# Eight routed experts computed for their own tokens only, in blocks of 128 rows gathered through DRAM, instead of for all 512 tokens

### What does this kernel compute?

```python
x = x + slot_attention(layernorm(x), ctx)      # 3 iterations
x = x + head_attention(layernorm(x))           # 16 heads
x = x + ffn(layernorm(x))

def _expert(xf, w1, w3, w2):                   # [512,256], [512,256], [256,512]
    return jax.nn.silu(xf @ w1) * (xf @ w3) @ w2
def ffn(xf):                                   # xf: 512 x 512
    logits = xf @ router_w + router_b          # 8 columns
    topk_vals, topk_idx = jax.lax.top_k(logits, 2)
    sparse = full_like(logits, -inf).at[arange(T)[:, None], topk_idx].set(topk_vals)
    gates = jax.nn.softmax(sparse, axis=-1)    # 0 for six experts of eight
    routed = jax.vmap(_expert, in_axes=(None, 0, 0, 0))(xf, routed_w1, routed_w3, routed_w2)
    shared = jax.vmap(_expert, in_axes=(None, 0, 0, 0))(xf, shared_w1, shared_w3, shared_w2)
    return jnp.einsum('etd,te->td', routed, gates) + shared.sum(axis=0)
```

### What does the change do?

The shared experts run as 8 blocks (expert, 128 tokens) and the routed ones as 15 blocks of 128 rows. 1,024 pairs of row and expert, with each expert's rows filled up to a multiple of 128, take at most 15 blocks. The routing gives each pair a row in a DRAM scratch (`xg_scratch`), POOL scatters the normalised rows there as f16 halves (8 indirect transfers of 128 rows), and SP's transposing loads bring each block back with the features on partitions. In every block the tokens are now stationary and w1 and w3 move together (512 columns); the hidden values come out with tokens on partitions and are turned by two transposes. Which expert owns a block is read into a register of TensorE, and the weights' addresses come from it. All eight routed experts' halves stay in SBUF (`wall`), six chunks of 512 columns for each, made in place of the raw words by ACT (high) and DVE (low), six chunks behind each of the first eight blocks. The routed outputs are stored to DRAM block by block (ACT's queue), gathered row by row (8 indirect transfers by POOL) and summed with their gates by DVE. The scratch is cleared in the projection stage by SP's queue.

In the diff "..." stands for lines left out; the functions before stand above.

```diff
 MAGIC = 1597463007.0
+CHUNKS = DC + HH
+NB = (2 * ROWS) // P + NE - 1
...
             for n in range(NS):
-                load_w13(sp, dram.shared, n, e, n)
-                load_w2(sp, dram.shared, n, e, n)
+                load_expert(sp, dram.shared, n, e.raw[n], e.shared_in[n])
...
@@ -1130,6 +1133,8 @@
         @block.sync
         def _(sp):
             sp.dma_start(wo_raw[:], dram.Wo.rearrange("(c p) d -> p c d", p=P)).then_inc(wo_in, 16)
+            sp.wait_ge(cleared, 1)
+            sp.dma_start(e.xg_d.rearrange("(b p) d -> p b d", p=P), nothing[:].unsqueeze(1).to_broadcast([P, NB, 2 * D])).then_inc(e.zeroed, 16)
             for s in range(2):
                 sp.wait_ge(proj_out, HG * (s + 1))
@@ -1137,6 +1142,10 @@
                     sp.dma_start(folded[s][:, ii:HC:4, :], raw[32 * ii:32 * ii + 32, HG * s:HG * s + HG, :]).then_inc(moved, 16)
             sp.wait_ge(moved, 8 * 16)
+        @block.gpsimd
+        def _(pool):
+            pool.memset(nothing[:], 0.0).then_inc(cleared, 1)
         @block.scalar
         def _(act):
...
@@ -1477,20 +1486,17 @@
             project(RT - 1)
-def load_w13(eng, weights, ex, e, slot):
+def load_expert(eng, weights, ex, dst, landed):
     for j in range(2):
-        src = weights[j][bass.ds(ex, 1)].rearrange("a (c p) n -> (a p) c n", p=P)
-        eng.dma_start(e.raw[:, slot, j].rearrange("p (c n) -> p c n", c=src.shape[1]), src).then_inc(e.w13_in[slot], 16)
-def load_w2(eng, weights, ex, e, slot):
-    src = weights[2][bass.ds(ex, 1)].rearrange("a (c p) n -> (a p) c n", p=P)
-    eng.dma_start(e.raw[:, slot, 2].rearrange("p (c n) -> p c n", c=src.shape[1]), src).then_inc(e.w2_in[slot], 16)
+        eng.dma_start(dst[:, 0:DC * D].rearrange("p (c n) -> p c n", c=DC)[:, :, j * HH * P:(j + 1) * HH * P],
+                      weights[j][ex].rearrange("(c p) n -> p c n", p=P)).then_inc(landed, 16)
+    eng.dma_start(dst[:, DC * D:CHUNKS * D].rearrange("p (c n) -> p c n", c=HH),
+                  weights[2][ex].rearrange("(c p) n -> p c n", p=P)).then_inc(landed, 16)
...
         yb = ctx.enter_context(nc.psum_tensor("e_y", [P, RT, D], F32))
...
+        hid = ctx.enter_context(nc.psum_tensor("e_hid", [P, 2, D], F32))
+        gTb = ctx.enter_context(nc.psum_tensor("e_gTb", [P, D], F32))
+        route = ctx.enter_context(nc.psum_tensor("e_route", [P, D], F32))
+        wall = sb("e_wall", [P, 2 * CHUNKS * NE + 3, D], F16)
+        ws = sb("e_ws", [P, NS, 2, CHUNKS, D], F16)
+        in_0, in_1, in_2 = e.free
+        xn, xT = (in_0[:, j * RT * D:(j + 1) * RT * D] for j in range(2))
+        xn, xT = xn.rearrange("p (t d) -> p t d", t=RT), xT.rearrange("p (c r) -> p c r", c=DC)
+        x16 = in_0[:, 2 * RT * D:3 * RT * D].bitcast(F16).rearrange("p (t i d) -> p t i d", t=RT, i=2)
+        shared_raw = e.raw
+        got = in_1[:, 0:2 * RT * D].rearrange("p (j t d) -> p j t d", j=2, t=RT)
+        ysb = in_1[:, 2 * RT * D:3 * RT * D].rearrange("p (b d) -> p b d", b=RT)
+        xs = in_2[:, 0:RT * D].bitcast(F16).rearrange("p (i c r) -> p i c r", i=2, c=DC)
+        xg = in_2[:, RT * D:2 * RT * D].bitcast(F16).rearrange("p (b c r) -> p b c r", b=4, c=2 * DC)
+        g32 = in_2[:, 2 * RT * D:2 * RT * D + 2 * HH * P].rearrange("p (b h) -> p b h", b=2)
+        th = in_0[:, 3 * RT * D:].rearrange("p (b h) -> p b h", b=2)
+        gs = in_1[:, 3 * RT * D:].bitcast(F16).rearrange("p (b i h r) -> p b i h r", b=2, i=2, h=HH)
...
+        NSB = NS * RT
+        NALL = NSB + NB
+        NW = NE * CHUNKS
+        def wall_raw(n):
+            return wall[:, 2 * n + 3:2 * n + 5].rearrange("p s d -> p (s d)").bitcast(F32)
+        def wall_half(reg, i, chunk):
+            span = wall[:, 3 * i:3 * i + 2 * NW].rearrange("p (n s) d -> p n s d", s=2 * CHUNKS)
+            return span[:, bass.ds(reg, 1), 2 * chunk].rearrange("p a d -> p (a d)")
+        def chunks_in(b):
+            return (min(CHUNKS * b, NW), min(CHUNKS * (b + 1), NW))
...
@@ -1553,17 +1577,16 @@
         def _(sp):
             sp.dma_start(rw[:], dram.router_w.rearrange("(c p) n -> p c n", p=P)).then_inc(r_in, 16)
             sp.dma_start(rb_row[:], dram.router_b.partition_broadcast(P)).then_inc(r_in, 16)
-            with sp.Fori(0, NE // 2) as i:
-                for u in range(2):
-                    n = NS + 2 * i + u
-                    sp.wait_ge(w13_lo, n - 1)
-                    load_w13(sp, dram.routed, 2 * i + u, e, u)
-                    sp.wait_ge(w2_lo, n - 1)
-                    load_w2(sp, dram.routed, 2 * i + u, e, u)
+            for n in range(NE):
+                load_expert(sp, dram.routed, n, wall[:, 2 * CHUNKS * n + 3:2 * CHUNKS * (n + 1) + 3].rearrange("p s d -> p (s d)").bitcast(F32),
+                            wall_in[n])
+            sp.wait_ge(scattered, 2 * RT * 16)
+            for k in range(NB):
+                if k >= 4:
+                    sp.wait_ge(hid_done, NSB + k - 3)
+                sp.dma_start_transpose(xg[:, k % 4], e.xg_d[k * P:(k + 1) * P, :]).then_inc(xg_in[k % 4], 16)
             for t in range(RT):
-                sp.wait_ge(y_out, t + 1)
+                sp.wait_ge(summed, t + 1)
                 sp.dma_start(out.rearrange("b k d -> (b k) d")[t * P:(t + 1) * P, :], rows[:, t]).then_inc(o_out, 16)
             sp.wait_ge(o_out, 16 * RT)
@@ -1571,144 +1594,266 @@
         def _(pool):
             for n in range(NE):
                 pool.memset(rank[:, n:n + 1], float(NE - n)).then_inc(consts, 1)
+            for k in range(NB):
+                pool.memset(block_no[:, k:k + 1], float(k)).then_inc(consts, 1)
+            for j in range(2):
+                pool.memset(sums[j][:], 0.0).then_inc(consts, 1)
+            pool.affine_select(out=earlier[:], in_=c.ones32[:], compare_op=ALU.is_gt, fill=0.0,
+                               base=0, pattern=[[1, P]], channel_multiplier=-1).then_inc(consts, 1)
+            pool.wait_ge(e.zeroed, 16)
+            pool.wait_ge(x16_hi, 1)
+            pool.wait_ge(x16_lo, 1)
+            pool.wait_ge(placed, 1)
+            for t in range(RT):
+                for j in range(2):
+                    pool.indirect_dma_start(e.xg_d[:, :], bass.IndirectOffsetOnAxis(where_i[:, j, t:t + 1], axis=0),
+                                            x16[:, t].rearrange("p i d -> p (i d)"), None).then_inc(scattered, 16)
+            for s in range(RT):
+                pool.wait_ge(y_stored[s], 16 * len(range(s, NB, RT)))
+            pool.wait_ge(ws_lo, NS)
+            pool.wait_ge(ws_hi, NS)
+            for t in range(RT):
+                for j in range(2):
+                    pool.indirect_dma_start(got[:, j, t], None, y_d[:, :],
+                                            bass.IndirectOffsetOnAxis(where_i[:, j, t:t + 1], axis=0)).then_inc(got_in[t], 16)
         @block.scalar
         def _(act):
...
+            def shared_high(s):
+                act.wait_ge(e.shared_in[s], 48)
+                act.activation(ws[:, s, 0].rearrange("p c d -> p (c d)"), shared_raw[s], ACT.Copy, scale=WS).then_inc(ws_hi, 1)
+            def wall_high(first, end):
+                for n in range(first, end):
+                    if n % CHUNKS == 0:
+                        act.wait_ge(wall_in[n // CHUNKS], 48)
+                    if n >= 2:
+                        act.wait_ge(wall_lo, n - 1)
+                    act.activation(wall[:, 2 * n], wall_raw(n), ACT.Copy, scale=WS).then_inc(wall_hi, 1)
+            def tanh_of(b):
+                act.wait_ge(hid_done, b + 1)
+                if b >= 2:
+                    act.wait_ge(g_done, b - 1)
+                act.activation(th[:, b % 2], hid[:, b % 2, 0:HH * P], ACT.Tanh, scale=0.5 / WS).then_inc(tanhd, 1)
+            def turned_high(b):
+                act.wait_ge(g_turned, b + 1)
+                if b >= 2:
+                    act.wait_ge(down_done, b - 1)
+                act.copy(gs[:, b % 2, 0], gTb[:, 0:HH * P].rearrange("p (h r) -> p h r", h=HH)).then_inc(gs_hi, 1)
+            def y_out(k):
+                act.wait_ge(down_done, NSB + k + 1)
+                if k == 0:
+                    act.wait_ge(ws_lo, NS)
+                if k >= RT:
+                    act.wait_ge(y_stored[k % RT], 16 * (k // RT))
+                act.activation(ysb[:, k % RT], yb[:, k % RT], ACT.Copy, scale=1.0 / (WS * GS)).then_inc(y_copied, 1)
+                act.wait_ge(y_copied, k + 1)
+                act.dma_start(y_d[k * P:(k + 1) * P, :], ysb[:, k % RT]).then_inc(y_stored[k % RT], 16)
+            shared_high(0)
             for t in range(RT):
                 act.wait_ge(x_turned, t + 1)
                 act.copy(xT[:, :, t * P:(t + 1) * P], yb[:, t, :].rearrange("p (c r) -> p c r", c=DC)).then_inc(x_out, 1)
             act.wait_ge(x_out, RT)
...
+            act.copy(xs[:, 0], xT).then_inc(x_hi, 1)
+            act.wait_ge(x_ready, RT)
+            act.copy(x16[:, :, 0], xn).then_inc(x16_hi, 1)
+            for b in range(NALL + 2):
+                if b == 1:
```

(253 more changed lines are left out.)

110 lines of the change are left out of this document (5 added, 105 removed).

### Where does the old version spend its time?

One profiled execution on the slowest core, in us unless ns is written; L12 is line 12 of the kernel. 1 busy time (PEld: TensorE's weight loads), 2 busy tenths in 40 slices (PEclk: granted clock), 3 DMA queues, 4 the chain that ended last, 5 costly groups with the idle time before them and its releaser, 6 DMA issues. The chain is left out here.

```text
span 997.8 us, 37855 instructions
## 1 busy us (share of the span) xinstructions
PE 849.2 (85%) x17542; PEld 680.1 (68%) x17542; DVE 600.6 (60%) x1024; ACT 359.4 (36%) x651; POOL 123.4 (12%) x355
## 2 busy tenths in 40 slices
PE   3697699989889988799897897756979768999997
PEld 1545589979889978799897887754556543444443
DVE  3776566948757767759577654245257644364553
ACT  2674524315434334253254111003455233232330
POOL 3021012121304113121213020100000000000000
PEclk9798899999999999999999999888968867999999
DMA  9867950380743353903907342030320011423201
GB/s 345 304 146 135 254 99 5 63 223 4 125 160 52 73 166 46 238 6 51 226 13 122 100 90 43 15 132 26 85 54 22 16 49 64 126 81 108 84 0 42
DMA packets 157733, 99.69 MB, mean 100 GB/s; under 512 B 128844, under 2 KB 141188, under 8 KB 154380
## 3 DMA queue, kind: packets, MB, share of 16 engines
q1 hardware_dynamic: 150576, 93.63, 37.4%
q10 hardware_dynamic: 6540, 2.63, 1.1%
q0 software_dynamic: 464, 1.08, 0.5%
HBM read 59.84 MB, written 2.88 MB: 63 GB/s over the span
## 5 line engine op out<-in xcount | busy, mean ns | idle before, releaser
L984 PE MATMUL score<-qa,ctxT 128*128 128x64 f16 x3744 | 122.0, 196 | 23.1 <-issue 14.0
L984 PEld LDWEIGHTS score<-qa,ctxT 128*128 128x128 f16 x3744 | 118.0, 100 | 25.7 <-issue 15.4
L1003 PE MATMUL score<-qa,unit 128*128 128x64 f16 (+1 forms) x2496 | 119.3, 196 | 8.8 <-issue 7.2
L1003 PEld LDWEIGHTS score<-qa,unit 128*128 128x128 f16 (+1 forms) x2496 | 118.0, 100 | 11.4 <-issue 11.4
L935 PEld LDWEIGHTS gate<-hs,whhT 128*128 128x128 f16 x3456 | 111.8, 100 | 17.1 <-issue 10.8
L935 PE MATMUL gate<-hs,whhT 128*128 128x64 f16 x3456 | 114.2, 196 | 10.4 <-issue 9.8
L1003 PE MATMUL score<-scratch,unit 128*128 128x64 f16 (+1 forms) x1248 | 117.7, 195 | 3.4 <-issue 3.4
L1003 PEld LDWEIGHTS score<-scratch,unit 128*128 128x128 f16 (+1 forms) x1248 | 112.7, 100 | 1.9 <-issue 1.9
L1735 PE MATMUL e_hid<-e_xs,e_ws 128*128 128x512 f16 x480 | 110.1, 391 | 0.0
L935 PE MATMUL gate<-qa,Bt 128*128 128x64 f16 x3456 | 105.0, 193 | 2.8 <-DVE qa L758 2.8
L935 PEld LDWEIGHTS gate<-qa,Bt 128*128 128x128 f16 x3456 | 102.6, 98 | 3.1 <-DVE qa L758 3.0
(11 more groups left out here) (232 smaller groups left out, 1303.3 us busy)
## 6 DMA issues: line engine op xcount, KB each, us to landing
unit<-in_ctx_dram SPq DMA_DIRECT2D x23, 1024.0 KB, 9.5
ctxT<-in_L_ffn_routed_w_dram SPq DMA_DIRECT2D x24, 512.0 KB, 4.0
ctxT<-in_L_xattn_gru_wih_dram SPq DMA_DIRECT2D x3, 1024.0 KB, 17.6
ctxT<-in_L_xattn_gru_whh_dram SPq DMA_DIRECT2D x1, 3072.0 KB, 25.9
ctxT<-in_L_attn_Wqkv_dram SPq DMA_DIRECT2D x12, 256.0 KB, 8.1
ctxT<-in_L_ffn_shared_w_dram SPq DMA_DIRECT2D x6, 512.0 KB, 6.3
tail<-in_ctx_dram SPq DMA_DIRECT2D x8, 130.0 KB
unit<-in_L_xattn_Wq_dram SPq DMA_DIRECT2D x1, 1024.0 KB, 5.8
```

The costliest lines, as they stand in the source:

```text
L984: mm = pe.matmul(score[n][:, t * K:(t + 1) * K], a, q, start=(k == 0), stop=(k == 3 * DC - 1), skip_group_check=True)
L1003: mm = pe.matmul(score[n][:, dc * K:(dc + 1) * K], a, q, start=first, stop=True, skip_group_check=True)
```

### What were the times without the change?

| | us |
|---|---|
| time, median of 2 runs | 999.85 (997.54 to 1002.16) |
| the profiled execution's own time | 999.63 |
| its span in the profile | 997.8 |
| of it, the expert stage | 808.4 to 997.8 |
| PE busy from 808 to 998 | 177.88 |
| DVE busy there | 93.40 |
| ACT busy there | 57.53 |
| granted PE clock there, share of full speed | 0.93 |
| DMA there: share of the engines' time, GB/s | 0.23, 72 |

### What happened to the run time?

Run time went down by 2.8%.

| | before | after |
|---|---|---|
| time, median, us | 999.85 (997.54 to 1002.16) | 971.60 (968.92 to 974.28) |
| ratio to before | | 0.9715 (95% interval 0.9641 to 0.979) |
| span of the profiled execution | 997.8 | 972.4 |
| expert stage in it | 808.4 to 997.8: 189.4 | 810.8 to 972.4: 161.6 |

What follows compares the result with a forecast made beforehand. It took a PE chain of 155 us for ten experts as the bound. After the change, routed work starts near 886 us, 68 + 8 + 4 us lead to 966, the tail to 986: forecast 987 us, range 965 to 1022.

Steps and rivals of the forecast that it cites:

- main mechanism: Expert stage: about 54 us of PE work goes, but comes back almost whole as serial conversion and a scatter-gather tail.
- The barrier: Before the first routed block: all 48 routed chunks must be converted, ending last on DVE; routed work starts near 886 us.
- the term that failed: Routed blocks: 15 x 4.5 = 68 us, plus some 8 us for reading owner registers and 4 us for last turn and down.
- the sum: Stage after the change: routed work from near 886 us, its blocks to 966, then store, gathers and sums to 986.
- the way named to a slower kernel: Routed matmuls: register arithmetic or PE's low clock makes each 0.35 us instead of 0.216, 36 us more: 1023 us.
- The tail: After the last product: outputs' store 3 us, eight serial POOL gathers 12, two sums and final store 5, ending at 986.
- Clearing the scratch: Done earlier than the expert stage: 3.9 MB, about 10 us, which should hide.
- the whole 54 us: Expert stage: PE work removed by the change, some 54 us, said to come back almost whole, leaving about 1% faster.

### Why was the prediction right in its main mechanism and too small in its gain?

**The main cause.** The kernel is 28.3 us faster because TensorE multiplies routed rows only: 15 blocks of 128 rows take 62.7 us where eight experts with 512 rows took 119.2, which is 56.5 us less. 18.7 us come back ahead of routed work, nearly all because it starts only after all eight experts' weights are converted, and 9.2 us in the tail of store, gather and sum. That it is the count of rows was shown by computing all rows in the new form, 32 blocks instead of 15: 1041.5 us against 998.8 of the old kernel, and 69.9 us over the changed one, 4.11 us for each block added.

**What bounds the stage before.** The prediction read a gapless TensorE chain of 10.36 + 5.18 us for each of ten experts, 155 us in all, so that a cut of the matmuls would be felt at once. For the eight routed experts this is right: TensorE had no gap there before or after, and the part fell from 119.2 to 62.7 us with its matmuls. For the shared ones it was a misreading: the stretch from the first `hidden` to the first routed one took 38.5 us where two `hidden` and one `down` would be 25.9, because the two `hidden` ran for 12.84 and 12.91 us at a granted clock of 0.81, and 3.0 us of ACT and DVE and 4.5 us for the matmuls that spread the gates lay between.

**The barrier.** It said that DVE's serial work would set the start of routed work, near 886 us, and that the 12.6 MB of loads would not. The start was 882.9. The chunk was priced at 0.69 us from two larger sizes and took 0.686. With half of the low halves computed twice, DVE was busy for 14.4 us more, the stretch ahead of routed work grew by 13.8 us and the kernel by 13.0; with the conversions spread over more blocks and each of the first eight routed blocks waiting only for the experts that it can need, that stretch shrank by 17 us and the kernel took 959.8 us. The last weights landed at 850.3 us and the first gathered rows at 866.6, both well before 882.9. No run changed ACT's half of the conversion, which alternates with DVE's, so what a faster DVE alone would give is open.

**The routed blocks: the term that failed.** From the first routed matmul to the end of the last product the sum had 80 us: 15 blocks of 4.5 us, 8 us for reading the owner registers and 4 for the last steps. It measured 67.9 (882.9 to 950.8). A block took 4.11 us: 18 matmuls at 216 ns are 3.89, and the two transposes 0.22, where the prediction had about 0.5 for them and, in the sum, another 0.1 without a reason. The register reads and the addresses computed from them cost nothing that the chain shows: `up` follows `down` without a gap, and the weights for 15 blocks are addressed through a register in each matmul. So 8 us of the sum stood for nothing and 6 for blocks priced too high, less 2.7 that the first block's low clock cost. In the trace the kernel ended at 972.4 us where the sum's chain ended at 986: the routed blocks are 12 us of that, the earlier start 3, and the tail took 1.6 back.

**The clock.** TensorE at its low level through the routed part was the way named to a slower kernel, at 0.35 us a matmul. The half-idle shared stretch did have a mean granted clock of 0.83 of full speed, and after a wait of 8.8 us the first routed block took 5.27 us for 12 matmuls, at a granted clock of 0.52 and 0.44 us a matmul. But the very next took 2.59, and the clock was 1.00 from there to the last `up`. So the price was 2.7 us, once, and not 36. Where the conversions were spread, TensorE came to the first routed block without a wait, and that block took 2.59 us for its 12 matmuls. The Trainium skill, in "TensorE: Matmul & The Clock Gate", section "Wait — 56ns, not 53.3ns?", has 215.7 ns start to start for 512 columns at 2.4 GHz and 426.7 ns at 1.2 GHz; the trace agrees with the first (2.59 us for 12 is 216 ns) and is close to the second (5.27 us for 12 is 439 ns).

**The tail.** The sum had 20 us behind the last product; it measured 21.6 (950.8 to 972.4). That it came so near is partly luck: the gathers had 12 us, by the landing time of small loads on POOL, and took 15.0, while the store, the sums and the final store had 8 and took 6.6. Eight gathers took POOL 0.94 to 1.33 us each with 0.30 us between them, and the last landed 4.7 us after its issue. With eight plain loads of consecutive rows on SP's queue in their place (which bring the wrong rows), the last rows landed 6.0 us sooner after the store, and the kernel took 964.5 us, 7.1 us less. The Trainium skill, in "DMA: Bandwidth & Descriptors", section "SWDGE vs HWDGE vs iDMA", says that POOL's transfers have their descriptors computed by software and those of SP and ACT by hardware, with the faster setup. The trace agrees in the issue: about 1.3 us for a gather on POOL against about 0.5 us for a plain load on SP, each with the gap behind it.

**Clearing the scratch** was said to hide, at about 10 us. The transfer took 15.0 us to land in the stage of the projections. In the trace of the changed kernel the expert stage starts 2.4 us later than before, but in four variants with the same clearing it started between 807.5 and 809.8 us, around the 808.4 of the old kernel. So no cost of it can be told from this scatter of 3 us.

**The odds.** Within 2% was called the likeliest, at 0.50, and faster by over 2% had 0.33. The measured 2.85% is the latter. The range 965 to 1022 holds the time. The view that nearly the whole 54 us would come back was too dark: of the 56.5 us by which the routed part fell about half came back (18.7 + 9.2), and not the 41 of 54 that 987 us stands for.

### What carries over to other kernels?

Where a change skips work on the bounding engine, price first what now has to be finished before that engine may start, and what follows its end: here a barrier on all weights gave back most of 19 out of 56 us, and letting each block wait only for what it may need made the kernel 12 us faster. A wait can cost more than its length: here TensorE's waits of 4.1, 8.8 and 12.4 us in three traces were each followed by a block at the low clock, 2.6 to 2.7 us more. Price a matmul chain by its matmuls, without an allowance for control that no row shows. A gather of rows at the very end of a kernel is paid in full, the issue of each transfer included: here 15.0 us from store to rows, 9.4 of them between the first issue and the last.

### What did the runs show of the hardware that was not expected?

- Reading a register from SBUF on TensorE for each block, and addressing 18 matmuls through it, left no gap in the chain: 4.11 us from block to block, with 15 blocks and with 32.
- Where the conversions were spread over more blocks, a single wait of 4.1 us on TensorE brought the clock down to its low level: the next 12 matmuls took 5.22 us instead of 2.59.
- An indirect transfer of 128 rows occupied POOL for 0.94 to 1.41 us, but the very first one for 4.25 us.
